# A graph attention layer on one core: the prologue rebuilt, with fixed factor scales, a running maximum and the choice of path read last

**Profile.** How to read it: one execution, slowest core, us unless ns; L and a number is a source line. 1 busy time by engine, 2 the same in 40 slices (tenths; PEclk the granted TensorE clock), 3 DMA queues, 4 the chain that set the end, 5 groups by cost and what they waited for, 6 DMA issues and landing times.

```text
span 220.8 us, 6298 instructions
## 1 busy us (share of the span) xinstructions
PE 202.1 (92%) x2269; PEld 183.6 (83%) x2269; DVE 197.1 (89%) x308; ACT 170.5 (77%) x268; POOL 50.2 (23%) x50
## 2 busy tenths in 40 slices
PE   7498975999999979999999999999999999999990
PEld 7397864899888868999999989999999899999980
DVE  0989777999999999999699989996999999969983
ACT  2165879999999727999988289999881999995042
POOL 1479220000000000009710000196100002960023
PEclk9979999799999999999999999999999999999998
DMA  5999959999999996999999999999999999102002
GB/s 182 385 413 410 406 201 324 263 387 407 410 405 410 405 412 225 324 387 365 381 382 417 414 404 410 403 347 408 379 419 413 411 408 407 68 0 96 0 3 95
DMA packets 20178, 71.68 MB, mean 325 GB/s; under 512 B 2368, under 2 KB 2624, under 8 KB 20160
## 3 DMA queue, kind: packets, MB, share of 16 engines
q1 hardware_dynamic: 19296, 69.74, 82.0%
q0 software_dynamic: 432, 1.57, 1.7%
q10 hardware_dynamic: 432, 0.13, 0.2%
HBM read 69.34 MB, written 2.10 MB: 324 GB/s over the span
## 4 chain that ended last, share of the span: by engine, by line
PE 54%; ACT 15%; DVE 14%; issue 8%; POOL 5%; DMA 2%; DVEq 0%; ACTq 0%; POOLq 0%
PE ps L439 34%; PE ps L442 17%; ACT mask L527 10%; DVE w L797 9%; POOL w L299 4%; DMA xs<-in_x 2%; ACT en L599 1%; ACT acc L601 1%; ACT cp L570 1%; DVE gs L804 1%; DVE bst L664 1%; POOL res L338 1%; DVE w L789 1%; DVE w L793 1%; ACT L549 1%
## 5 line engine op out<-in xcount | busy, mean ns | idle before, releaser
L439 PE MATMUL ps<-gs,w 128*128 128x258 f16 x1024 | 175.9, 274 | 5.8 <-DVE w L797 4.1
L442 PE MATMUL ps<-gs,w 128*128 128x129 f16 x1024 | 174.7, 220 | 0.0
L797 DVE SCALAR_TENSOR_TENSOR w<-cp,cqp,mask 128x1024 f32<-128x1024 bf16 (+1 forms) x124 | 151.8, 1278 | 0.0
L527 ACT ACTIVATE mask<-ring 128x1024 bf16<-128x1024 int32 x124 | 124.6, 1052 | 5.3 <-DVE w L797 3.4
L439 PEld LDWEIGHTS ps<-gs,w 128*128 128x128 f16 x1024 | 100.4, 98 | 21.6 <-issue 8.5
L442 PEld LDWEIGHTS ps<-gs,w 128*128 128x128 f16 x1024 | 100.6, 98 | 0.4
L327 POOL TENSOR_TENSOR res<-acc,xs 128x1024 f32<-128x1024 f32 x3 | 30.0, 10001 | 131.5 <-ACT acc L601 131.5
L587 ACT COPY acc<-ps 128x516 f32<-128x516 f32 x6 | 3.5, 589 | 14.9 <-PE ps L442 14.9
L299 POOL TENSOR_SCALAR w<-xs,rstd,shift 128x128 f32<-128x128 f32 x22 | 11.5, 534 | 8.8 <-DVE shift L679 8.8
L804 DVE SCALAR_TENSOR_TENSOR gs<-hs,vf,gs 128x129 f16<-128x129 f32 x32 | 11.1, 348 | 1.9 <-ACT gs L565 1.9
L565 ACT ACTIVATE gs<-hs,vf 128x129 f16<-128x129 f32 x32 | 12.3, 411 | 0.0
(11 more groups left out here) (83 smaller groups left out, 88.7 us busy)
## 6 DMA issues: line engine op xcount, KB each, us to landing
ring<-in_adjT SPq DMA_DIRECT2D x128, 512.0 KB, 7.4
xs<-in_x SPq DMA_DIRECT2D x4, 512.0 KB, 6.2
out<-res POOLq DMA_DIRECT2D x3, 512.0 KB, 8.0
out<-res SPq DMA_DIRECT2D x2, 256.0 KB, 2.0
wT_sb<-in_wT ACTq DMA_DIRECT2D x1, 64.0 KB, 4.9
ww<-in_W ACTq DMA_DIRECT2D x1, 64.0 KB, 5.9
a_sb<-in_a ACTq DMA_DIRECT2D x1, 1.0 KB, 6.8
```

What stands on the lines that cost most here:

```text
L439: nc.tensor.matmul(ps[:, i, 0:2 * D], hi, gs[:, jb, :], start=(jb == 0), stop=False)
L442: last = nc.tensor.matmul(ps[:, i, 0:D], lo, gs[:, jb, 0:D], start=False, stop=(jb == T - 1))
L527: nc.scalar.activation(mask[:, jb % MR, :], ring[:, jb % R, :], ACT.Relu, scale=LIFT).then_inc(mask_ready, 1)
L797: nc.vector.scalar_tensor_tensor(w[:, jb % WR, :], cp[:, bass.ds(s * SC, SC)], cqp[:, jb, 1:2], mask[:, jb % MR, :], ALU.max, ALU.min).the ...
```

**Old kernel.**

| What | Before |
|---|---|
| Time, median of 3 runs | 222.66 us |
| Profiled execution: its own time / span of its trace | 222.56 us / 220.8 us |
| Busy share TensorE, VectorE, ScalarE, GpSimd | 92%, 89%, 77%, 23% |
| First statistics of `x` begin | 5.62 us |
| Second activation table load (L549) | 26.48 us, 1.28 us long |
| Flag written / adjacency loads resume | 29.39 us / 30.79 us |
| First product with `w` (L439) | 33.40 us |
| Mean granted TensorE clock | 0.98 |

**Reference program.**

```python
h = relu(layernorm(x)) @ W
s1, s2 = h @ a[:128, 0], h @ a[128:, 0]
e = leaky_relu(s1[:, None] + s2[None, :], 0.2)
attention = softmax(where(adj > 0, e, -9e15), axis=1)
out = x + elu(attention @ h)
```

**Change tried.**

- The factors `cqf` get a fixed exponent offset instead of one from the global maximum; values over the fp16 range are clipped, and the bounds go into the flag.
- `vf` is scaled by the extreme of s2 over the first 16 tiles, found with one transpose, instead of that over all tiles.
- Factors of the first 8 tiles are made after two groups; two banks of turned columns give `cp` for super tile 0 only. The other 24 columns are turned with one transpose, written to DRAM by GpSimd's queue and read back broadcast to all partitions.
- The reciprocal root is exp(-0.5 ln(var + eps)), by groups of 4 tiles; `x` comes in five chunks.
- The first four weight blocks are multiplied in three passes over banks, with the products for the mean and the row between them. The mean rows are two fp16 parts instead of three bf16 ones.
- Warm-up products in the middle of the prologue are gone. The subtraction of 1 from `xs` is gone; the sum after the exponential is ordered anew, with `en` handed to GpSimd.
- The flag is computed from bounds late and read by every engine after its main work.

```diff
-    GC = GT * P
-    CT = 8
-    C = T // CT
+    CHUNK = (1, 1, 2, 2, 2)
+    C = len(CHUNK)
...
@@ sync
+            with sp.Fori(1, S * T // R) as r:
+                ...
             general = chosen(sp)
-            with sp.If(general == 0):
-                with sp.Fori(1, S * T // R) as r:
-                    ...
+            sp.wait_ge(last_out, 32)
@@ gpsimd
+            pool.wait_ge(rows_ready, 1)
+            pool.dma_start(scratch[:, :], c_rows).then_inc(rows_out, 16)
+            pool.wait_ge(rows_out, 16)
+            pool.dma_start(cp[:, SC:N], scratch[:, :].rearrange("t q -> (t q)").partition_broadcast(P)).then_inc(c_in, 16)
@@ tensor: after the products of h of group g
+                if g == 3:
+                    pe.wait_ge(cq_ready, 1)
+                    c_wide(0)
+                    c_wide(1)
+                if g == 5:
+                    pe.wait_ge(low_ready, 1)
+                    pe.wait_ge(c_copied, 1)
+                    nc.tensor.transpose(ps[:, 6, 0:P], low[:, :].to_broadcast([P, P]), ident[:, :]).then_inc(low_turned, 1)
...
+            pe.wait_ge(c_copied, 2)
+            wait_h(pe, G - 1)
+            for jb in range(GB0):
+                products(0, True, jb, range(0, HB))
+            pe.wait_ge(ysum_ready, 1)
+            pe.wait_ge(bias_ready, 1)
+            nc.tensor.matmul(ps[:, 6, 0:F], square[:, :], ww[:, H0:H1], start=True, stop=True).then_inc(mean_mm, 1)
+            pe.wait_ge(cq_ready, 2)
+            nc.tensor.transpose(ps[0:T - ST, 7, 0:P], cqp[:, ST:T, 0], ident[:, :]).then_inc(rows_turned, 1)
+            wait_h(pe, G)
+            for jb in range(GB0):
+                products(0, True, jb, range(HB, HB + 2))
+            pe.wait_ge(mean_ready, 1)
+            pe.wait_ge(rows_ready, 1)
+            for jb in range(GB0):
+                products(0, True, jb, range(HB + 2, ST))
@@ scalar
+                nc.scalar.activation(logv[:, b], mv[:, b, 1], ACT.Ln, bias=EPS).then_inc(log_ready, 1)
+                act.wait_ge(log_ready, g + 1)
+                nc.scalar.activation(rstd[:, b], logv[:, b], ACT.Exp, scale=-0.5).then_inc(rstd_ready, 1)
...
+            deviations(7)
+            sanitise(0, 0, True)
+            rectify(6)
+            read_h(5)
+            act.wait_ge(bias_ready, 1)
+            nc.scalar.activation(vf[:, 0:RUN_GROUPS * GT], hs[:, 0:RUN_GROUPS * GT, NS2], ACT.Exp, bias=bias_v[:, :],
+                                 scale=-1.0).then_inc(v_ready, 1)
+            rectify(7)
+            act.wait_ge(consts_ready, 1)
+            g_high(0)
+            sanitise(0, 1, True)
+            g_high(1)
+            read_h(7)
...
+            factors(slice(ST, T))
+            sanitise(0, 2, True)
+            nc.scalar.activation(vf[:, RUN_GROUPS * GT:T], ...).then_inc(v_ready, 1)
+            g_high(2)
+            g_high(3)
+            sanitise(0, 3, True)
+            g_high(4)
+            act.wait_ge(mean_mm, 1)
+            nc.scalar.mul(mean_rows[:, 0:F], ps[0:64, 6, 0:F], MEAN).then_inc(mean_hi, 1)
+            act.wait_ge(rows_turned, 1)
+            nc.scalar.copy(c_rows, ps[0:T - ST, 7, 0:P]).then_inc(rows_ready, 1)
@@ vector
+            for g in range(G):
+                moments(g)
+                ...
+                if g >= 1:
+                    normalise(g - 1)
+                aggregate(g)
+                if g == 5:
+                    split(1, slice(0, ST))
+            c_copy(0)
             normalise(G - 1)
+            wait_h(dve, RUN_GROUPS)
+            nc.vector.tensor_reduce(low[:, :], hs[:, 0:RUN_GROUPS * GT, NS2], AX.X, ALU.min).then_inc(low_ready, 1)
+            c_copy(1)
+            dve.wait_ge(low_turned, 1)
+            step(nc.vector.tensor_reduce(runmin[:, :], ps[:, 6, 0:P], AX.X, ALU.min))
+            nc.vector.tensor_scalar(bias_v[:, :], runmin[:, :], LOGSCALE, None, ALU.add).then_inc(bias_ready, 1)
...
+            weights(0, 0, True)
+            read_h(6)
+            g_low(0)
+            weights(0, 1, True)
+            g_low(1)
+            dve.wait_ge(yT_ready, G)
+            ...
+            split(2, slice(ST, T))
+            for jb in range(2, GB0):
+                weights(0, jb, True)
+                g_low(jb)
+            dve.wait_ge(mean_hi, 1)
+            nc.vector.scalar_tensor_tensor(mean_rows[32:64, 0:F], ps[32:64, 6, 0:F], MEAN, mean_rows[32:64, 0:F],
+                                           ALU.mult, ALU.subtract).then_inc(mean_ready, 1)
+            for jb in range(GB0, T):
+                weights(0, jb, True)
+                g_low(jb)
```

More of the change, by code:

```diff
@@ L230, in gat_kernel, with h_tiles, wait_h @@
         gen_out = sem("gen_out")
-        C_DVE = (0, 2)
-        C_ACT = tuple(g for g in range(G) if g not in C_DVE)
-        DVE_TILES = [1] * (G - 2) + [2, 2]
+        DVE_TILES = [1, 1, 1, 1, 1, 1, 1, 3]
+        H_DVE = (6,)
+        H_ACT = tuple(g for g in range(G) if g not in H_DVE)
+        RUN_GROUPS = G // 2
         block = ctx.enter_context(nc.Block())
+        def h_tiles(g):
+            v = ps[:, 2 + 2 * (g % 2):4 + 2 * (g % 2), :].rearrange("p b (k c) -> p (b k) c", k=2)
+            return hs[:, g * GT:(g + 1) * GT, 0:HC], v[:, :, 0:HC]
+        def wait_h(eng, n):
+            if any(g < n for g in H_ACT):
+                eng.wait_ge(h_act, len([g for g in H_ACT if g < n]))
+            if any(g < n for g in H_DVE):
+                eng.wait_ge(h_dve, len([g for g in H_DVE if g < n]))
         def chosen(eng):
@@ L298, in _ @@
                     t = g * GT + k
[L299 to L300 removed]
+                    last = nc.gpsimd.tensor_scalar(xn[:, g % XN, k, :], xs[:, t, :], mv[:, t, 0:1],
+                                                   rstd[:, t:t + 1], ALU.subtract, ALU.mult)
                 last.then_inc(xn_pool, 1)
[L303 removed]
@@ L316, in _ @@
[L316 to L319, removed]
-            general = chosen(pool)
[L322 to L340, removed]
@@ L341, in _ @@
+            pool.wait_ge(xm_ready, 1)
+            for k in range(4):
+                b = slice(k * QB, (k + 1) * QB)
+                pool.wait_ge(last_relu, k + 1)
+                nc.gpsimd.tensor_tensor(res[:, b, :], res[:, b, :], xm[:, b, :], ALU.add).then_inc(relu_x, 1)
+            general = chosen(pool)
             with pool.If(general == 1):
+                pool.wait_ge(last_out, 32)
                 with pool.Fori(0, T) as t:
@@ L360, in turn, with c_wide @@
                 last.then_inc(xT_ready, 1)
-            def keep_warm(bank, n):
-                for _ in range(n):
-                    nc.tensor.matmul(ps[:, bank, 0:P], tiny[:, :], tiny[:, :], start=True, stop=True)
+            def c_wide(n):
+                for k in range(GT):
+                    last = nc.tensor.transpose(ps[:, 6 + n, k * P:(k + 1) * P],
+                                               cqp[:, n * GT + k, 0:1].to_broadcast([P, P]), ident[:, :])
+                last.then_inc(c_turned, 1)
             pe.wait_ge(ident_ready, 1)
@@ L446, in products, with quarters @@
                     last.then_inc(w_used, 1)
-            def super_tile(s, first):
-                for jb in range(0, T - LAST, GB):
-                    for half in range(2):
-                        if first and jb == 0:
-                            pe.wait_ge(c_dve, len([g for g in C_DVE if g // HB <= half]))
-                            pe.wait_ge(c_act, len([g for g in C_ACT if g // HB <= half]))
-                        if jb == 0 and not first:
-                            pe.wait_ge(acc_ready, (s - 1) * 2 + (half + 1))
-                        for k in range(GB):
-                            products(s, first, jb + k, range(half * HB, (half + 1) * HB))
+            def quarters(s, first):
                 for quarter in range(4):
@@ L465, in super_tile @@
                         products(s, first, jb, range(quarter * QB, (quarter + 1) * QB))
+            pe.wait_ge(c_copied, 2)
+            pe.wait_ge(consts_ready, 1)
+            wait_h(pe, G - 1)
[9 more added lines that the diff above has]
+                products(0, True, jb, range(HB, HB + 2))
+            pe.wait_ge(mean_ready, 1)
+            pe.wait_ge(rows_ready, 1)
+            for jb in range(GB0):
+                products(0, True, jb, range(HB + 2, ST))
+            for jb in range(GB0, T - LAST, GB):
+                for half in range(2):
+                    for k in range(GB):
+                        products(0, True, jb + k, range(half * HB, (half + 1) * HB))
+            quarters(0, True)
+            with pe.Fori(1, S) as s:
+                for jb in range(0, T - LAST, GB):
+                    for half in range(2):
+                        if jb == 0:
+                            pe.wait_ge(acc_ready, (s - 1) * 2 + (half + 1))
+                        for k in range(GB):
+                            products(s, False, jb + k, range(half * HB, (half + 1) * HB))
+                quarters(s, False)
+            pe.wait_ge(viol_ready, 1)
```

(171 more changed lines are left out.)

367 lines of the change are left out of this document (150 added, 217 removed).

**Estimate beforehand.** VectorE and ScalarE were taken to bound the kernel to the end of super tile 0, TensorE from super tile 1. 222.7 - 7.5 (earlier fifth weight) + 0.3 (late flag) = 215.5, stated as 215.0 us, range 209.5 to 219.5.

**Effect.** The kernel now needs 7.5% more time.

The changed kernel takes 239.79 us (median of 4 runs, 239.1 to 240.48), the kernel before, run beside it, 222.56 us: a ratio of 1.0752, 95% interval 1.0707 to 1.0797. It is slower by 17 us.

What follows compares the result with a forecast made beforehand.

Steps and rivals of the forecast that it cites:

- the three later super tiles keep their length: Super tiles 1 to 3, bound by TensorE (44.66 of 45.00 us busy): their length was to stay unchanged.
- the first weight begins at 20.5 us: Prologue: VectorE, no longer waiting for global maximum, flag and 32 turned columns, starts its first weight 11 us earlier.
- the way to a slower time: ScalarE's prologue: two 1.28 us table loads per group, up to 20 us, some 14 not fitting; 229 us, slower chance 0.07.
- The stretch from the first to the fifth weight: Start of super tile 0: ScalarE owes masks and other work and awaits TensorE's mean product; weights at 20.5 and 32 us.
- reading the choice of path last: End of the kernel: the flag is read beside the last output transfer, adding 0.3 us.
- at the fifth weight: Super tile 0: fifth weight at 32 us instead of near 39.5, so 7.5 us earlier, the gain entering the sum.

**Why the prediction was wrong.**

The prediction was 215.0 us, faster; the time is 239.79 us, where the kernel before takes 222.56 us. The step that failed first is that the sum put the loads of activation tables at nothing; the second that the three later super tiles keep their length; the third that the first weight begins at 20.5 us.

- **Main cause: the activation tables.** The sum took logarithm and exponential to cost little on ScalarE, and put two loads for each group of tiles down only as the way to a slower time, with up to 20 us of loads of which 14 would not fit, and 229 us. That is what happened: 16 loads of 1.283 us, 20.5 us on ScalarE, in a program that had 2. With the one table that holds both functions loaded first and nothing else changed, 15 loads fall away, the first weight begins at 28.1 us instead of 39.7, and the kernel takes 227.2 us instead of 239.8. So 12.6 us of the 17 us are these loads, close to the 14 that the prediction gave them. The low clock of TensorE in the prologue isn't the cause: with the loads still there, 96 rows and an average clock of 0.79 instead of 0.63 in 8 to 40 us, the first weight began only 0.3 us earlier. The time went past the 229 us because the points that follow were not in its sum. That the two functions sit in different tables held for the tables this program loaded, not for all there are. The Trainium skill (ScalarE: Activation LUTs, Table sets: the hidden batching unit) says that a logarithm followed by an exponential needs one load, since one set holds both. This program didn't get that set by itself: its trace shows a load before each of the 16 activations, and one load in all once that set is loaded by hand.
- **"The three TensorE-bound super tiles keep their length" failed.** The change cuts the product for the mean from 96 rows to 64, which looks like less work. In the trace a 64-row product between 128-row ones costs 0.28 us, a 96-row one 0.07 us, eight times in each super tile, and TensorE has no time to spare there: super tiles 1 and 2 take 45.5 us of it instead of 43.6 to 43.7. With 96 rows again, beside the one table, the time falls from 227.2 to 222.9 us; the old kernel with 64 rows goes from 222.6 to 228.3 us. The Trainium skill (TensorEngine Tiling (Array Packing), Key Properties) says that a change of tiling mode drains TensorE; 64 rows stand among its modes (Available Configurations), 96 do not. The idle time before 31 of the 32 products with 64 rows (4.9 us), and before none with 96 rows, agrees with it; no row shows the drain itself.
- **The first weight at 20.5 us was too early even without these two.** With one table and 96 rows it begins at 27.4 us. The prediction counted VectorE's work with short waits, and left out that GpSimd's normalisation changes its form: (x minus mean) times a factor takes 0.79 us a tile, x times a factor plus a shift 0.44 us. With the old form back the first weight begins at 25.0 us. The 4.5 us that remain lie in the chain from statistics over ScalarE, GpSimd and TensorE and back for each group: VectorE still waits 5.9 us there for the roots from ScalarE. That part was read in the trace, not taken apart by a run.
- **The stretch from the first to the fifth weight was right in its cause and about right in size.** The prediction had 11.5 us for it, because ScalarE waits for the mean's product and owes masks and rows; measured were 11.1 us, and 10.2 us with one table and 96 rows, where the kernel before took 7.5 us. In the changed kernel the first four weights follow each other as before (6.0 against 6.1 us); the loss is between the fourth and the fifth, where VectorE waits 2.4 us for the mean row and 0.8 us for a mask.
- **The end cost more than its term.** The prediction added 0.3 us for reading the choice of path last. From the last weight on the changed kernel takes 1.4 us more than the 11.3 us before, and with one table and 96 rows 0.6 us more. In that last case the choice is written at 219.2 us of a span of 221.3 us, beside the last output transfer, and from VectorE's last sum to the end 2.9 us pass against 3.1 us before: the late reading shows no cost of its own there. The loss stands ahead of that sum, which begins at 218.4 us instead of 217.7.

With the loads and the 64 rows taken away the rebuilt prologue is level with the old one (222.9 against 222.6 us, interval of the ratio 0.996 to 1.006). The first weight is then 4.6 us earlier (27.4 against 32.0 us). The detour over the mean and the rows leaves 1.9 us of that at the fifth weight (37.6 against 39.5 us), where the prediction had 7.5 us. At the end of super tile 0 TensorE has 0.8 us left (its first half is done at 80.6 against 81.4 us), because the low half of `gs` for the last block is now made after that block's weight and TensorE waits 1.1 us for it; the later super tiles and the end use up the rest. This way of the gain was read in the traces; no run took the detour or the order of the halves apart.

**What to carry to other kernels.**

Before two activation functions are put in turns, look in the trace for the loads between them: that a set with both exists doesn't mean that the program uses it, and a load stands in the engine's order, where no idle time of others hides it. Where an engine has no idle time, count a small product by what stands next to it: fewer rows can cost more. An estimate of an early stage has to follow the chain over all engines for one group, and not only the busiest engine's work.

**What the runs showed of the hardware.**

- An activation table load takes 1.283 us, and the activation behind it starts at once (in the changed kernel a load from 9.32 us, the next activation at 10.62 us).
- A product over 64 rows among products over 128 rows costs 0.28 us (changed kernel), one over 96 rows with the same 129 columns 0.07 us (the same kernel with 96 rows and one table).
- GpSimd takes 0.79 us for subtract-and-multiply on a 128x128 fp32 tile (changed kernel, median of 22) and 0.44 us for multiply-and-add (kernel before, and the changed kernel with one table, 96 rows and the old form put back), both with two scalars for each partition.
- The sum of 128x1024 on GpSimd beside VectorE's weights takes 2.36 us in the changed kernel, from a dense tile, and 10.0 us in the kernel before, which reads a tile of 129 columns for each 128; what makes the difference was not tried.
- TensorE's granted clock is 0.50 to 0.51 (its level of 1.2 GHz) in 8 to 24 us of the changed kernel, where TensorE is busy for 8.28 of 16 us and waits for the normalised tiles; with one table and 96 rows it is 0.58 in 8 to 16 us and 0.99 in 16 to 24 us, where it is busy for 5.67 and 5.77 of 8 us.
